# Asking for weights one at a time around an attention-to-FFN hand-over, and bringing the last head's row sums to all partitions with TensorE and ScalarE

**Profiler page.** How to read it: one execution, slowest core, us unless ns; L and a number is a source line. 1 busy time by engine, 2 the same in 40 slices (tenths; PEclk the granted TensorE clock), 3 DMA queues, 4 the chain that set the end, 5 groups by cost and what they waited for, 6 DMA issues and landing times.

```text
span 2421.1 us, 31984 instructions; the slowest of 8 cores (2405.3 to 2421.1 us)
## 1 busy us (share of the span) xinstructions
PE 2322.5 (96%) x11284; PEld 1019.3 (42%) x11284; DVE 835.9 (35%) x1503; ACT 595.0 (25%) x756; POOL 78.3 (3%) x148
## 2 busy tenths in 40 slices
PE   5899999999878799999999999999999999999999
PEld 2344444444333244444444444444444444444444
DVE  3442246666552145333333332111233333333011
ACT  2344347777663232011111110000111111110000
POOL 1000000000000000000000000000000000000000
PEclk9999999999988899999999999999999999999999
DMA  9524111212554740324432245677124432244872
GB/s 158 102 35 70 18 27 37 55 38 46 106 89 86 178 139 14 68 49 83 83 63 51 52 78 109 166 163 172 36 48 83 83 63 51 52 79 75 193 155 88
DMA packets 59592, 202.33 MB, mean 84 GB/s; under 512 B 10512, under 2 KB 14992, under 8 KB 51248
## 3 DMA queue, kind: packets, MB, share of 16 engines
q0 software_dynamic: 23808, 139.99, 33.2%
q1 hardware_dynamic: 35632, 60.29, 8.0%
HBM read 314.75 MB, written 25.49 MB: 141 GB/s over the span
## 4 chain that ended last, share of the span: by engine, by line
PE 86%; DMA 7%; DVE 4%; issue 2%; ACT 1%; DVEq 0%; SPq 0%; ACTq 0%; POOL 0%; POOLq 0%
PE pq L341 86%; DMA wc_rl<-linv_d 2%; DMA dw_ev<-xo_oc 1%; DMA wc_lt<-lrow_d 1%; DMA lrow_d<-wc_l 1%; DMA linv_d<-wc_lr 1%; DMA pp_xlnown<-x_tiles 0%; DMA wkv_wk<-wk_h 0%; DVE pp_acat L993 0%; DVE wkv_wv L824 0%; DVE wc_acc L968 0%; DVE wc_acc L972 0%; DVE wc_qv L940 0%; ACT wc_p L1228 0%; DVE pq L846 0%
## 5 line engine op out<-in xcount | busy, mean ns | idle before, releaser
L341 PE MATMUL pq<-dv_xln,dw_wsl 128*128 128x512 bf16 x3584 | 810.1, 379 | 0.1
L341 PEld LDWEIGHTS pq<-dv_xln,dw_wsl 128*128 128x128 bf16 x3584 | 350.2, 98 | 424.3 <-issue 3.5
L1228 ACT ACTIVATE ds_s<-pq 128x512 bf16<-128x512 f32 x224 | 122.2, 595 | 1131.8 <-PE pq L341 1131.8
L341 PE MATMUL pq<-dx_x2s,dw_wsl 128*128 128x512 bf16 x1792 | 390.4, 379 | 1.7 <-DVE ds_x L1163 1.4
L1228 ACT ACTIVATE wc_p<-pq,gl_nb 128x1024 bf16<-128x1024 f32 (+4 forms) x288 | 296.4, 1042 | 121.8 <-PE pq L341 119.2
L1163 DVE TENSOR_TENSOR ds_x<-ds_s,pq 128x512 bf16<-128x512 bf16 x108 | 74.3, 688 | 650.3 <-PE pq L341 643.4
L341 PEld LDWEIGHTS pq<-dx_x2s,dw_wsl 128*128 128x128 bf16 x1792 | 174.8, 98 | 214.4 <-issue 4.5
L341 PE MATMUL pq<-wc_p,pp_V 128*128 128x512 bf16 (+3 forms) x576 | 165.4, 370 | 21.9 <-DVE wc_acc L970 13.4
L1194 DVE TENSOR_TENSOR dx_stg<-pq,dx_stg 128x512 f32<-128x512 f32 x64 | 41.7, 687 | 331.4 <-PE pq L341 301.9
L341 PE MATMUL pq<-dp_c,dw_wsl 128*128 128x512 bf16 x512 | 149.5, 379 | 1.7 <-DVE dp_d L1121 1.7
L341 PE MATMUL pq<-pp_xlnown,wc_wq 128*128 128x512 bf16 x512 | 147.5, 384 | 2.2 <-DVE wc_q L915 2.2
(11 more groups left out here) (160 smaller groups left out, 1548.2 us busy)
## 6 DMA issues: line engine op xcount, KB each, us to landing
dw_wsl<-w_h POOLq DMA_DIRECT2D x56, 1216.0 KB, 9.4
dw_wsl<-w2b_h POOLq DMA_DIRECT2D x16, 960.0 KB, 10.5
dw_wsl<-w2a_h POOLq DMA_DIRECT2D x16, 896.0 KB, 9.8
wa_xr<-x_tiles POOLq DMA_DIRECT2D x6, 2048.0 KB, 15.7
wc_wq<-wq_h POOLq DMA_DIRECT2D x16, 512.0 KB, 5.9
wc_rl<-linv_d SPq DMA_DIRECT2D x16, 512.0 KB, 5.0
dw_ev<-xo_oc SPq DMA_DIRECT2D x32, 256.0 KB, 4.1
wo_w<-wo_h POOLq DMA_DIRECT2D x16, 512.0 KB, 13.2
```

The source lines that it names most:

```text
L341: return e.matmul(out, w, x, start=start, stop=stop, skip_group_check=True)
L1228: return e.activation(out=out, in_=src, func=func, **kw)
```

**Old kernel.**

| what | value |
|---|---|
| the profiled execution, its span on the slowest core | 2422.6 us, 2421.1 us |
| TensorE matmul busy, whole span | 2322.5 us (96%) |
| 540 to 600 us (heads with Q): PE busy, granted clock, DMA share | 58.73 of 60 us, 1.00, 0.20 |
| 640 to 660 us | 14.82 of 20 us, 0.90, 0.79 |
| 700 to 720 us | 11.33 of 20 us, 0.77, 0.85 |
| 720 to 740 us | 14.80 of 20 us, 0.81, 0.07 |
| 760 to 780, 780 to 800, 800 to 820 us (W_o): PE busy | 11.71, 9.37, 13.54 of 20 us each |
| the same three: matmuls recorded, granted clock | 51, 40, 59; 0.74, 0.74, 0.83 |
| a full stretch of W_o in the chain, from 860.65 us | 73.22 us for 365 matmuls |
| a full stretch of the FFN in the chain, from 1002.69 us | 474.61 us for 2198 matmuls |
| ScalarE exponential of 128x1024 | 1042 ns mean |
| the first two f32 broadcasting matmuls of LayerNorm 1 in the chain | 1.97 us together |

**Computes.**

```python
# x: (2, 4096, 2048) f32; 16 query heads, 4 key/value heads, head size 128
def attn(h):
    q, k, v = h @ wq + bq, h @ wk + bk, h @ wv + bv          # split into heads
    s = einsum('bqhgd,bkhd->bhgqk', q, k) / sqrt(128)
    s = where(causal, -1e9, s)
    o = einsum('bhgqk,bkhd->bqhgd', softmax(s), v)
    return o.reshape(B, S, 2048) @ wo + bo
def ffn(h):                                                   # F = 7168, 8 experts, LoRA rank 32, top 2
    rw, sel = top_k(softmax(h @ Wg.T), 2);  rw = rw / rw.sum()
    out = 0
    for k in range(2):
        e = sel[:, k]
        x1 = h @ W1.T + lora(A1, B1, e);  x3 = h @ W3.T + lora(A3, B3, e)
        x2 = silu(x1) * x3
        out += (x2 @ W2.T + lora2(A2, B2, e, x2)) * rw[:, k:k+1]
    return out
x = x + attn(layernorm(x))
x = x + ffn(layernorm(x))
```

**Patch.** Four things are done. The GpSimd queue asks for W_o tiles one at a time, each behind a point that TensorE has reached (`s_pe` counts score pairs), and for FFN slices and the two LoRA tiles each behind a W_o tile (`oo_pe`). The last head's row sums no longer go through DRAM: two f32 matmuls with constant selectors add the rows and spread them to 128 partitions, and ScalarE makes the reciprocal as exp(-ln(l)). Residual tiles 4 to 7 are asked for once the last head's row sums are made, their place in SBUF being now that of `p` buffers and no more of `rl`. At the beginning, Q of head 1's first half is taken off PSUM before the norm of head 0, and the first Q matmuls of head 2 wait for less. W_o tile 3 goes to another bank and the first `stats` and `logits` stand elsewhere in TensorE's order.

```diff
+    _la, _lb = (np.zeros((128, 128), np.float32) for _ in range(2))
+    _la[[0, 32, 64, 96], :] = 1.0
+    _lb[[16, 48, 80, 112], :] = 1.0
...
         WC2 = Arena(nc, WC.off, SB_GLB, 'wc2')
-        p_sb = [WC2.al(f'p{i}', [128, TOWN], BF16) for i in range(NPB)]
         acc_sb = [WC2.al(f'acc{i}', [128, TOWN], F32) for i in range(2)]
         rl_sb = WC2.al('rl', [128, TOWN], F32)
+        p_base = WC2.off
+        p_sb = [WC2.al(f'p{i}', [128, TOWN], BF16) for i in range(NPB)]
...
-            return (pb[7], pb[0], pb[1], pb[2])[m] if m < 4 else pb[7 if m % 2 == 0 else 4]
+            return (pb[7], pb[0], pb[1])[m] if m < 3 else pb[7 if m % 2 == 0 else 4]
... in q_mm (TensorE)
+                    elif (g, half) == (2, 0):
+                        e.wait_ge(S['q_out'], 2)
... in o_mm (TensorE)
-                    elif m < 4:
+                    elif m < 3:
                         e.wait_ge(S['exp'], NH * NPR)
+                    elif m == 3:
+                        e.wait_ge(S['acc'], 5 * NH)
                     elif m == 4:
                         e.wait_ge(S['xres'], 1)
-                    elif m == 5:
-                        e.wait_ge(S['acc'], 5 * NH)
... after the last head (TensorE)
             o_mm(0, 6, NH - 1)
+            e.wait_ge(S['exp'], NH * NPR)
+            e.wait_ge(S['l_sb'], NH)
+            e.wait_ge(S['dS'], 32)
+            mm(pb[2][:, 0:512], sela_sb, l_sb, True, True)
+            mm(pb[3][:, 0:512], selb_sb, l_sb, True, True).then_inc(S['lb_pe'], 1)
             for m in range(1, 4):
                 o_mm(m, 0, NH - 1)
... in the loop over W_o tiles (TensorE)
-                elif m % NCH:
+                elif m == 4:
+                    stats(0)
+                elif m == 5:
+                    stats(1)
+                    logits(0)
+                elif m > 5:
... VectorE
             def normalise(h):
-                e.wait_ge(S['dB'], 16 * (h + 1))
+                if h == NH - 1:
+                    e.wait_ge(S['rl'], 2)
+                else:
+                    e.wait_ge(S['dB'], 16 * (h + 1))
...
             e.wait_ge(S['kmax'], 3)
+            q_evac(1, 0)
             q_norm(0)
             q_bound(0)
+            q_evac(1, 1)
             for v in range(3):
                 q_select(0, v)
-            q_evac(1, 0)
-            q_evac(1, 1)
...
             o_evac(NH - 1, 2)
-            l_recip(NH - 1)
             normalise(NH - 1)
... ScalarE, after the last exponentials
+            e.wait_ge(S['lb_pe'], 1)
+            e.wait_ge(S['norm'], NH - 1)
+            act(rl_sb, pq[1][:, 0:TOWN], AF.Ln).then_inc(S['rl'], 1)
+            e.wait_ge(S['rl'], 1)
+            act(rl_sb, rl_sb, AF.Exp, scale=-1.0).then_inc(S['rl'], 1)
... GpSimd queue
+            def load_wo(oc):
+                e.dma_start(out=wo_t[oc], in_=wo_h[oc]).then_inc(S[f'dO{oc // 2}'], 16)
+            wo_after = {8: 0, 9: 1, 12: 2, 13: 3, 15: 4}
...
             for g in range(2, NH):
                 e.wait_ge(S['q_pe'], 2 * (g - 2) + 2)
                 e.dma_start(out=wq_sb[g % 2], in_=wq_h[g]).then_inc(S[f'dQ{g % 2}'], 16)
-                if g == NH - 2:
-                    e.wait_ge(S['s_pe'], 12 * NPR)
-                    for oc in range(6):
-                        e.dma_start(out=wo_t[oc], in_=wo_h[oc]).then_inc(S[f'dO{oc // 2}'], 16)
+                if g in wo_after:
+                    oc = wo_after[g]
+                    e.wait_ge(S['s_pe'], 4 * (oc // 2 + 1) * NPR)
+                    load_wo(oc)
+            e.wait_ge(S['s_pe'], 13 * NPR)
+            load_wo(5)
             e.wait_ge(S['q_pe'], 2 * NH)
             for oc in range(8, NCH):
-                e.dma_start(out=wo_t[oc], in_=wo_h[oc]).then_inc(S[f'dO{oc // 2}'], 16)
+                e.wait_ge(S['s_pe'], 14 * NPR + 4 * (oc - 8))
+                load_wo(oc)
             e.wait_ge(S['s_pe'], NH * NPR)
             for oc in range(6, 8):
-                e.dma_start(out=wo_t[oc], in_=wo_h[oc]).then_inc(S[f'dO{oc // 2}'], 16)
+                load_wo(oc)
...
             e.wait_ge(S['norm'], NH)
             for n in range(NSL - 1):
+                e.wait_ge(S['oo_pe'], 4 + 3 * n)
                 load(n)
             e.wait_ge(S['oo_pe'], NCH)
             e.dma_start(out=a1st, in_=a1_h).then_inc(S['dA'], 16)
+            e.wait_ge(S['oo_pe'], NCH + 3)
             e.dma_start(out=a3st, in_=a3_h).then_inc(S['dA'], 16)
... Sync queue
-            for h in range(NH):
+            for h in range(NH - 1):
...
-            e.wait_ge(S['norm'], NH)
+            e.wait_ge(S['l_pe'], NH * NRD)
+            for m in range(NEV // 2, NEV):
+                xo_load(m)
             for m in range(NI):
                 half, oc = m // NCH, m % NCH
-                if m + NEV // 2 < NI:
+                if NEV // 2 <= m and m + NEV // 2 < NI:
                     xo_load(m + NEV // 2)
```

More of the change, by code:

```diff
@@ L106, in build_program @@
     c_sel8 = nc.inline_tensor(np.ascontiguousarray(_s8[:, 0:8]), name='c_sel8').ap()
+    _la, _lb = (np.zeros((128, 128), np.float32) for _ in range(2))
+    _la[[0, 32, 64, 96], :] = 1.0
+    _lb[[16, 48, 80, 112], :] = 1.0
+    c_sela = nc.inline_tensor(_la, name='c_sela').ap()
+    c_selb = nc.inline_tensor(_lb, name='c_selb').ap()
     c_onb = nc.inline_tensor(np.ones((128, 128), ml_dtypes.bfloat16), name='c_onb').ap()
@@ L179, in build_program @@
         x2_scr = [[DS.al(f'x2_{k}_{par}', [128, TD], BF16) for par in range(2)] for k in range(2)]
-        assert WC2.off <= ev_off + 4 * TD * 4
+        assert p_base <= ev_off and WC2.off <= ev_off + 4 * TD * 4
         def ev_of(m):
@@ L197, in build_program @@
         kmc = GLB.al('kmc', [128, 1 + NKV], F32)
+        sela_sb, selb_sb = stA[:, 0:128], stA[:, 128:256]
         idb_sb = GLB.al('idb', [128, 128], BF16)
@@ L231, in build_program @@
                   'c2x_pe', 'c2', 'w2_pe', 'w2c_pe', 'dn']
-        names += ['dCon', 'dC0', 'dC1', 'rtok', 'dQ0', 'dQ1', 'dA']
+        names += ['dCon', 'dS', 'lb_pe', 'rl', 'dC0', 'dC1', 'rtok', 'dQ0', 'dQ1', 'dA']
         names += [f'd{t}{p}' for t in ('X0', 'X1', 'K', 'V') for p in range(4)]
@@ L1478, in xo_load @@
                 e.dma_start(out=ev_of(m), in_=xo_oc[oc, :, half * TD:(half + 1) * TD]).then_inc(S[f'dE{(m + 4) % NEV}'], 16)
-            for h in range(NH):
+            e.wait_ge(S['mom_pe'], NCK)
+            for dst, src in ((sela_sb, c_sela), (selb_sb, c_selb)):
+                e.dma_start(out=dst, in_=src).then_inc(S['dS'], 16)
+            for h in range(NH - 1):
                 if h == 11:
```

**Estimate beforehand.** TensorE was taken to bound the kernel nearly everywhere, waiting for transfers where the change acts. About 59 us to gain, less 8, 2 and 5, with perhaps 1 from Q, gave 45 us: 2373 us, range 2360 to 2388.

**Effect.** Faster: a run takes 1.1% less time than it did.

The changed kernel takes 2392.2 us (median; three of four executions took 2391.4 to 2392.8) against 2417.8 us for the kernel before on the same chip, a ratio of 0.9892 with a 95% interval of 0.9878 to 0.9906. It is 26 us faster; 45 us were forecast, and the time lies above the forecast range.

The account below looks back on a forecast made before the run.

Parts of the forecast that it names:

- this term: Last head and early W_o, 760 to 820 us: 150 matmuls are 30 us of work, so 30 us are lost.
- waits that stay: Early W_o: 5 us subtracted from the gain for residual tiles that still meet FFN slices.
- the one on the last two heads: Heads 14, 15: 17 us lost and about 4 by clock; 8 subtracted for W_o loads still meeting row sums.
- The strongest way to be slower that the forecast named: Last heads and W_o: spread loads delay every row-sum transfer and residual tile, clock falls oftener; about 2428 us, slower 0.03.
- The forecast's reading of the chain: Heads 10 and 13 end 25 us after predecessors; head 12 takes 33.0, head 14 35.9 against about 18, 17 lost.
- Head 12 was forecast to win 8 us: Head 12, into which six W_o tiles are asked for, takes 33.0 us, of which 8 us are lost.
- The ln and exp: Last head: exp and ln, about 2.1 us, hide under the matmuls of W_o tiles 1 to 3.
- the f32 pair: Last head: 2 us subtracted from the gain for the two f32 matmuls.
- the order of Q: Beginning of the kernel: Q of head 1 may give 1 us.

**Why the forecast had the direction right and the size wrong.**

**The main cause of the gain is W_o.** Before, residual tiles 4 to 7 were asked for behind four FFN slices, and one of these loads took 35.8 us on the path. From the first residual addition to the first silu a core needed 168.7 us in the mean, after the change 147.5. Together with the last head this term had been put at 23 us (30 lost, less 2 for the f32 matmuls and 5 for waits that stay), and measured 23.1 us in the mean of the cores. With the slices in one go but the early request kept the stretch was 154.3 us, with the spacing kept but the later request 150.2: so the two halves of the change seem to overlap (no run undoes both). The match is closer than the reasoning behind it: the 5 us allowed for waits that stay were 3.0 in the mean of the cores but 7.7 on the slowest, measured against the 144.5 us that W_o takes with the slices put off.

**The step that failed is the one on the last two heads.** The forecast said that spreading the eight W_o transfers over heads 14 and 15 would leave 8 us of a loss of 21. Measured, these heads took 55.5 us before and 57.0 after, from the normalisation of head 12 to that of head 14; nothing was won. Two sizes were wrong:

- The floor. With the eight transfers left out the stretch is 41.2 us, 22.8 in head 14 and 18.4 in head 15. So 14.3 us were lost before (12.6 in head 14 and 1.7 in head 15), not 21 (17 and 4): I had taken 18 us for head 14, a head's time less one head's Q matmuls, and 4 us for the lower clock in head 15.
- What stays. As changed the loss is 57.0 - 41.2 = 15.8 us, twice the 8 that I allowed. A head's row sums make four transfers in a chain, and most of them met a weight tile: in head 14 the one of 4 KB took 3.26 us instead of 1.32, the broadcast of 512 KB 7.96 instead of 3.43. Asked for in one go, the eight delay head 14 most (35.5 and 20.6 us); spread, they delay both heads by about half (29.8 and 27.2). The kernel took 2392.8 us in one go and 2392.2 us spread. The strongest way to be slower that the forecast named, a small delay on every row sum instead of a large one on a few, is what happened in these heads, and it came out even. (Its figure for that case, 2428 us, was not worked out from any row.)

The forecast's reading of the chain had two slips: the heads that ended 25 us after their predecessors are 11 and 13 (25.7 and 25.3 us), not 10 and 13, and 35.9 less 18 is 18, not 17. Neither changes the step.

The TensorE clock follows: on the slowest core it was granted at 0.50 of full speed (1.2 of 2.4 GHz) from 702 to 712 us, while PE stood idle behind these transfers (7.96 us, until 707.46) and right after. Without the eight transfers it was 1.00 from 680 to 720 us on all eight cores.

The Trainium skill, "DMA: Bandwidth & Descriptors", section "Issuing engines are not separate DMA queues", says that transfers started by different engines run on the same 16 DMA engines and interleave. The trace agrees: the row sums go through the Sync queue and the weights through GpSimd's, and the 4 KB transfer slowed from 1.32 to 3.26 us.

**What was right.** Head 12 was forecast to win 8 us and won 7.8 (32.1 to 24.3): the six W_o tiles that stood there now come one at a time, four of them in heads 4, 5, 8 and 9, one in head 12 and one in head 13, all heads with a Q projection beside them. The ln and exp, 2.08 us, were hidden, and the f32 pair took 1.88 us where 2 was assumed. From the copy of the last row sums to the first addition every core now needs 13.7 us, which PE fills with matmuls, against 14.3 to 17.6 before; 2.2 us less in the mean, most likely from bypassing DRAM for the last head, which no run isolates. The start won 3.5 us up to head 11, where 1 was put down for the order of Q: 2.6 us of it by the first normalisation, and the granted clock between 300 and 360 us, 0.94 or 0.97 by core before, is now 1.00 on every core. No run changes that order alone.

**The slowest core.** Of the 45 us that were forecast, heads 14 and 15 were to give 13 and lost 1.5; the start gave 2.5 more than was put down. That makes 33, and the mean span fell by 32.5 us, the slowest core's by 31.4, and the timed median by 26. The profiled execution of the kernel before was one of its longer ones (2422.6 us against a median of 2417.8), so some 5 us of the difference are its own. Cores still differ in W_o, 144.5 us on two of them and 152.2 on the slowest, because FFN slices and residual tiles meet there. With the slices behind W_o tile 22 all eight cores needed 144.5 or 144.6 us, and the kernel 2386.2.

**Given back at the end.** Removing both remaining waits at once, eight transfers left out and slices late, gave 2375.8 us and not the 2362 to 2368 that I expected of it. The FFN stretch was the same (1270.7 us), but the last stage, from the last silu on, took 219.4 us instead of 212.0, in a wait for one partial-sum tile that took 19.3 us to land on core 0. With the eight transfers alone left out it took 217.4 us. My first guess was that cores in step meet in memory: with both waits removed all cores enter the FFN within 4.3 us of each other (876.8 to 881.1), in the changed kernel within 15.1 (890.8 to 905.9). The runs do not bear this out as the main reason: with the eight left out alone the cores are 12.9 us apart and the last stage takes 217.4 us, with the slices in one go 12.8 us apart and 212.3. What the two longer endings share is the order at the DMA engines. Without the eight transfers a weight slice starts 0.9 to 2.1 us ahead of the Sync queue's store and tile on all eight cores of both runs; with them the store starts 0.7 to 1.5 us ahead of the slice, on every core of the changed kernel and of the four other runs. The tile then takes 13.8 to 19.3 us in the former, 10.3 to 14.9 in the latter. Why leaving out eight transfers much earlier turns this order stays open; there the slice is asked for 0.28 us before the store instead of 0.15 to 0.17. The Trainium skill, "HBM Reference", section "Specifications (TRN2)", says that two cores share a domain's bandwidth; that may add to the spread among cores, but no run here shows which cores are in each other's way.

**What to carry to other kernels.**

Spreading bulk transfers helps only where there is slack: in heads with a Q projection beside them one weight tile per head cost nothing, in two heads without one, eight tiles cost 14 to 16 us however they were laid out. A chain of small dependent transfers pays at each hop that meets a bulk transfer; so think first of moving the bulk out of that stretch (leaving it out won 15.8 us in these heads; another place for it was not tried) or of shortening the chain, and only then of its spacing. Ask first for what the next step waits for, and size a gain on the slowest core and with the stages behind it, since a part of it may be lost in the next transfer that had slack till then.

**What the hardware showed that was not expected.**

The same transfer of 256 KB, asked for among the same neighbours on its core, landed in 10.8, 13.7 and 19.3 us in three places (two cores of the changed kernel, one of the kernel with both waits removed). A change of some 0.1 us in when a weight slice of 960 KB was asked for went with a change in which of two queues moved first: on core 5 the Sync queue moved 0.26 MB in 4.5 us when it was first and 0.09 MB when it was second. And a transfer of 4 KB took 1.3 us with no weight tile in flight and 3.3 to 5.1 us beside weight tiles.
